# A fused attention and feed-forward layer: a new order on every engine, and other shares for VectorE and GpSimd

## What was changed

All instructions stay; the functions are the same too. The numbers in AT are new for nearly all steps, so that the order on every engine and on the DMA queue is another, and with it which step gets which bank of PSUM. HELPED is new as well. VectorE gives up one remainder of the mixed rows (mix_lo), one product step each of mul_QA and mul_QB, two remainders of queries (split_q_lo), and two remainders of the attention (attn_lo), counted net. It takes one step of mul_KB, one remainder of the squares (ksq_lo) and two of normalize. The other kinds keep their number of steps on each engine, some with other batches. Each shared step that VectorE gives up is GpSimd's. All 16 early fillers now stand in one row at the start, where three of them stood before the first exponentials.

```diff
 AT = {
...
-    "rope_add_q": [86, 173, 392, 789],
-    "split_q_lo": [106, 183, 493, 849],
-    "split_k_lo": [142, 286, 633, 972],
-    "recip": [479, 618, 818, 892, 1064, 1194, 1310, 1359],
-    "rows": [1364],
-    "B": [1376],
-    "R0": [99, 281, 673, 1347],
-    "R0+": [107, 287, 677, 1354],
-    "F0": [121, 455, 962, 1330],
-    "F0+": [125, 461, 966, 1351],
-    "F1": [133, 368, 970, 1332],
-    "F1+": [143, 373, 975, 1334],
-    "sum": [395, 437, 514, 587, 671, 802, 842, 871, 976, 1028, 1145, 1158, 1286, 1293, 1338, 1350],
-    "num_last": [1367],
-    "mul_QA": [81, 169, 370, 773],
-    "mul_QB": [77, 155, 344, 764],
-    "blank_q": [1, 147],
-    "blank_k": [0, 12],
-    "load_w": [2, 3, 6, 8, 47, 49, 56],
-    "load_trig": [9],
-    "turn": [195, 197, 198, 201, 205, 207, 213, 217, 220, 224, 228, 236, 240, 243, 249, 272, 284, 288, 296, 302,
...
-        1269],
-    "mask": [282, 303, 306, 341, 366, 388, 402, 408, 427, 453, 458, 463, 492, 518, 523, 533, 555, 590, 610, 624,
...
-        1312, 1328, 1336, 1339, 1344],
-    "warm": [5, 7, 10, 14, 16, 19, 21, 24, 27, 36, 39, 41, 45, 244, 257, 259, 1349, 1355, 1358, 1361, 1363, 1366,
-        1368, 1370, 1371, 1379, 1381, 1384, 1387, 1388, 1390, 1391, 1392, 1393, 1394, 1395, 1396, 1397],
...
+    "rope_add_q": [76, 172, 416, 744],
+    "split_q_lo": [112, 252, 446, 836],
+    "split_k_lo": [88, 359, 676, 899],
+    "recip": [482, 626, 874, 917, 1054, 1239, 1358, 1364],
+    "rows": [1365],
+    "B": [1355],
+    "R0": [104, 248, 651, 1322],
+    "R0+": [116, 254, 663, 1328],
+    "F0": [124, 437, 960, 1319],
+    "F0+": [132, 441, 963, 1320],
+    "F1": [146, 352, 1009, 1329],
+    "F1+": [160, 353, 1010, 1332],
+    "sum": [419, 473, 503, 552, 634, 717, 761, 766, 861, 987, 1073, 1099, 1166, 1210, 1295, 1341],
+    "num_last": [1398],
+    "mul_QA": [64, 163, 364, 735],
+    "mul_QB": [30, 151, 414, 711],
+    "blank_q": [3, 58],
+    "blank_k": [5, 282],
+    "load_w": [7, 13, 29, 32, 47, 94, 102],
+    "load_trig": [48],
+        "turn": [181, 189, 191, 196, 197, 201, 205, 210, 213, 214, 218, 226, 232, 236, 246, 253, 273, 280, 289, 292,
...
+        1234, 1261, 1262, 1267, 1268, 1270, 1277, 1285, 1287, 1288, 1293, 1296, 1301, 1307],
+        "mask": [287, 326, 348, 355, 403, 410, 417, 425, 431, 451, 463, 465, 470, 504, 506, 532, 541, 547, 570, 579,
...
+        1344, 1350, 1376, 1380, 1391],
+        "warm": [2, 10, 15, 18, 21, 24, 25, 31, 35, 37, 40, 45, 56, 59, 62, 66, 1330, 1331, 1333, 1334, 1336, 1342,
+        1349, 1354, 1356, 1360, 1361, 1368, 1369, 1371, 1372, 1375, 1377, 1381, 1383, 1385, 1386, 1390],
...
 }
...
 HELPED = {
-    "mix_lo": (0, 1),
+    "mix_lo": (0,),
     "blank_q": (),
     "blank_k": (0,),
-    "center": (0, 3, 8, 12),
-    "mul_QA": (0, 1),
-    "mul_QB": (0, 3),
+    "center": (1, 2, 12, 13),
+    "mul_QA": (0,),
+    "mul_QB": (1,),
     "mul_KA": (0,),
-    "mul_KB": (0,),
-    "normalize": (),
+    "mul_KB": (0, 2),
+    "normalize": (1, 6),
     "rope_add_q": (0, 1),
     "rope_add_k": (0,),
-    "split_q_lo": (0, 1, 2),
-    "split_k_lo": (3,),
-    "ksq_lo": (0, 3),
-    "y_gate": (1,),
-    "attn_lo": (0, 1, 2, 3, 6),
+    "split_q_lo": (0,),
+    "split_k_lo": (2,),
+    "ksq_lo": (0, 1, 3),
+    "y_gate": (3,),
+    "attn_lo": (0, 1, 5),
 }
```

More of the change, by code:

```diff
@@ L44 @@
 AT = {
[L45 to L48, removed]
-    "rope_add_q": [86, 173, 392, 789],
-    "rope_add_k": [131, 230, 599, 931],
-    "split_q": [91, 178, 454, 819],
-    "split_q_lo": [106, 183, 493, 849],
-    "split_k": [137, 252, 611, 957],
-    "split_k_lo": [142, 286, 633, 972],
[L55 to L68, removed]
-    "recip": [479, 618, 818, 892, 1064, 1194, 1310, 1359],
-    "spread": [541, 627, 852, 926, 1077, 1201, 1316],
@@ L71 @@
-    "spread_read": [562, 663, 899, 955, 1108, 1235, 1343],
-    "rows": [1364],
-    "B": [1376],
[L74 to L92, removed]
-    "R0": [99, 281, 673, 1347],
-    "R0+": [107, 287, 677, 1354],
-    "R1": [103, 237, 704, 1182],
-    "R1+": [117, 248, 708, 1186],
-    "F0": [121, 455, 962, 1330],
-    "F0+": [125, 461, 966, 1351],
-    "F1": [133, 368, 970, 1332],
-    "F1+": [143, 373, 975, 1334],
@@ L101 @@
[L101 to L107, removed]
-    "sum": [395, 437, 514, 587, 671, 802, 842, 871, 976, 1028, 1145, 1158, 1286, 1293, 1338, 1350],
-    "num": [460, 476, 521, 603, 761, 779, 820, 911, 1032, 1062, 1125, 1181, 1299, 1324, 1352],
@@ L139 @@
-    "turn": [195, 197, 198, 201, 205, 207, 213, 217, 220, 224, 228, 236, 240, 243, 249, 272, 284, 288, 296, 302,
[9 rows of a table removed]
-    "high": [232, 312, 380, 440, 501, 565, 650, 733, 811, 884, 944, 1045, 1092, 1167, 1219, 1276],
-    "low": [233, 315, 385, 446, 504, 567, 653, 736, 813, 887, 951, 1053, 1096, 1170, 1221, 1279],
-    "exp_pe": [253, 254, 256, 264, 269, 274, 275, 292, 295, 328, 332, 333, 334, 347, 349, 350, 359, 360, 364, 378,
[8 rows of a table removed]
-    "exp": [260, 266, 271, 276, 280, 285, 289, 299, 301, 335, 337, 342, 345, 352, 354, 357, 365, 369, 374, 386,
[8 rows of a table removed]
@@ L169 @@
-    "mask": [282, 303, 306, 341, 366, 388, 402, 408, 427, 453, 458, 463, 492, 518, 523, 533, 555, 590, 610, 624,
[7 rows of a table removed]
-    "copy": [372, 431, 491, 560, 644, 698, 816, 867, 971, 1023, 1113, 1149, 1227, 1289, 1335, 1348],
-    "send_hi": [235, 313, 383, 456, 506, 568, 654, 735, 814, 888, 947, 1051, 1097, 1169, 1222, 1280],
-    "send_lo": [238, 317, 390, 451, 511, 571, 658, 740, 817, 895, 961, 1057, 1104, 1176, 1230, 1283],
-    "blank_q": [1, 147],
-    "blank_k": [0, 12],
-    "blank_v": [4],
-    "spreads": [1284],
@@ L184 @@
-    "load_w": [2, 3, 6, 8, 47, 49, 56],
-    "load_trig": [9],
-    "load_bo": [52],
-    "w_hi": [20, 22, 32, 37, 48, 78, 79, 83],
-    "w_lo": [31, 35, 40, 44, 57, 89, 111, 138],
-    "shares": [33],
-    "wide": [53],
-    "bias": [84],
-    "bias_add": [105],
-    "read_QA": [68, 165, 327, 767],
-    "mul_QA": [81, 169, 370, 773],
-    "read_QB": [72, 144, 320, 719],
-    "mul_QB": [77, 155, 344, 764],
-    "read_KA": [93, 181, 403, 812],
-    "mul_KA": [97, 185, 470, 866],
-    "read_KB": [113, 210, 566, 908],
@@ L200 @@
-    "mul_KB": [120, 216, 573, 913],
-    "warm": [5, 7, 10, 14, 16, 19, 21, 24, 27, 36, 39, 41, 45, 244, 257, 259, 1349, 1355, 1358, 1361, 1363, 1366,
-        1368, 1370, 1371, 1379, 1381, 1384, 1387, 1388, 1390, 1391, 1392, 1393, 1394, 1395, 1396, 1397],
+    "aggr": [14, 78, 145, 467],
+    "rstd": [27, 41, 199, 464],
+    "T0": [61, 119, 244, 648],
+    "T1": [65, 111, 230, 650],
+    "rope_add_q": [76, 172, 416, 744],
+    "rope_add_k": [125, 327, 567, 888],
+    "split_q": [67, 207, 448, 857],
@@ new lines @@
+    "split_q_lo": [112, 252, 446, 836],
+    "split_k": [150, 334, 660, 941],
+    "split_k_lo": [88, 359, 676, 899],
+    "read_V0": [165, 243, 657, 937],
+    "read_V1": [83, 194, 743, 938],
+    "read_K0": [105, 208, 455, 868],
+    "read_K1": [106, 217, 647, 1059],
+    "square": [147, 240, 661, 1172],
+    "ksq_hi": [149, 333, 799, 1192],
+    "ksq_lo": [127, 338, 786, 1353],
+    "read_R0": [152, 267, 732, 1394],
+    "read_R1": [164, 263, 767, 1194],
+    "read_F0": [141, 459, 947, 1370],
@@ new lines @@
+    "read_F1": [157, 379, 977, 1367],
+    "load_y": [103, 475, 928, 1168],
+    "y_bias": [251, 561, 1103, 1392],
+    "y_gate": [258, 653, 1105, 1374],
+    "recip": [482, 626, 874, 917, 1054, 1239, 1358, 1364],
+    "spread": [548, 611, 746, 811, 1033, 1113, 1276],
+    "spread_read": [572, 640, 794, 821, 1069, 1167, 1297],
+    "rows": [1365],
+    "B": [1355],
+    "normalize_last": [1366],
+    "read_O0": [816, 1003, 1351, 1389],
+    "read_O1": [758, 1005, 1347, 1399],
+    "QA": [79, 135, 302, 757],
@@ new lines @@
+    "QA+": [84, 138, 304, 760],
+    "QB": [73, 155, 303, 721],
+    "QB+": [86, 156, 305, 726],
+    "KA": [80, 166, 397, 828],
+    "KA+": [91, 176, 398, 830],
+    "KB": [97, 193, 573, 902],
+    "KB+": [98, 195, 575, 909],
+    "V0": [107, 231, 591, 954],
+    "V0+": [120, 249, 597, 956],
+    "V1": [87, 158, 649, 957],
+    "V1+": [93, 161, 662, 959],
+    "K0": [96, 162, 478, 827],
+    "K0+": [100, 167, 479, 829],
+    "K1": [92, 177, 576, 1107],
+    "K1+": [99, 192, 577, 1108],
+    "R0": [104, 248, 651, 1322],
@@ new lines @@
+    "R0+": [116, 254, 663, 1328],
+    "R1": [110, 238, 691, 1202],
+    "R1+": [115, 250, 697, 1205],
+    "F0": [124, 437, 960, 1319],
+    "F0+": [132, 441, 963, 1320],
+    "F1": [146, 352, 1009, 1329],
+    "F1+": [160, 353, 1010, 1332],
+    "O0": [759, 1047, 1283, 1357],
+    "O0+": [763, 1053, 1289, 1363],
+    "O1": [729, 1048, 1284, 1346],
+    "O1+": [730, 1056, 1286, 1362],
+    "stats": [8, 9, 11, 12, 60, 70, 74, 75, 137, 139, 143, 144, 444, 456, 457, 458],
+    "center": [16, 19, 20, 26, 89, 90, 95, 113, 212, 215, 220, 224, 499, 592, 627, 632],
@@ new lines @@
+    "load_x": [0, 0, 51, 77, 131, 187, 241, 288],
+    "sum": [419, 473, 503, 552, 634, 717, 761, 766, 861, 987, 1073, 1099, 1166, 1210, 1295, 1341],
```

(54 more changed lines are left out.)

## What the kernel has to compute

```python
def layer(x, Wq, bq, Wk, bk, Wv, bv, Wo, bo, W_r, W_k, W_v, mu_r, mu_k):
    xn = layernorm(x)                                   # (32, 512, 256)
    # attention: 16 heads of width 16, causal
    Q, K, V = xn @ Wq.T + bq, xn @ Wk.T + bk, xn @ Wv.T + bv
    Q, K = rope(heads(Q)), rope(heads(K))
    scores = where(causal, einsum("bhqd,bhkd->bhqk", Q, K) / 4, -1e9)
    attn = merge(softmax(scores) @ heads(V)) @ Wo.T + bo
    # feed-forward: each token mixed with the one before it
    prev = concat([0, xn[:, :-1]], axis=1)
    xr, xk = mu_r * xn + (1 - mu_r) * prev, mu_k * xn + (1 - mu_k) * prev
    ffn = sigmoid(xr @ W_r) * (square(relu(xk @ W_k)) @ W_v)
    return x + attn + ffn
```

## Where the time went without the edit

| | before |
|---|---|
| time, median of 3 runs | 236.4 us (235.94 to 238.56) |
| the profiled execution, its span | 236.5 us (cores from 232.8 to 236.5) |
| TensorE busy | 228.2 us (96%) |
| VectorE busy | 193.0 us (82%) |
| ScalarE busy | 168.6 us (71%) |
| GpSimd busy | 139.1 us (59%) |
| chain of work that ended last | TensorE 70%, VectorE 19%, GpSimd 4% |

### Profiler output for the unedited kernel

The page is one execution under the profiler, slowest core; times in us unless marked ns, Lnnn a source line. Parts: engine busy times, 40 slices in busy tenths (PEclk is TensorE's granted clock), DMA queues, the critical chain, the costliest instruction groups (busy, mean ns, idle before and its releaser), DMA issues.

```text
span 236.5 us, 5262 instructions; the slowest of 8 cores (232.8 to 236.5 us)
## 1 busy us (share of the span) xinstructions
PE 228.2 (96%) x1742; PEld 156.0 (66%) x1742; DVE 193.0 (82%) x669; ACT 168.6 (71%) x300; POOL 139.1 (59%) x144
## 2 busy tenths in 40 slices
PE   5999999699999999999999999999999999999999
PEld 2468998477576666558587856677676566566664
DVE  7799897779999989887989994989989999850341
ACT  7667997627958496978778769668684989887200
POOL 8502027278696968369941486968578534674640
PEclk9999999979999999999999999999999999999999
DMA  5771689960658101017692031682922431101232
GB/s 114 241 194 50 150 189 200 203 107 2 193 125 223 37 16 40 17 45 201 157 245 44 5 109 51 193 222 81 228 59 74 130 109 31 46 25 34 75 112 89
DMA packets 20275, 26.42 MB, mean 112 GB/s; under 512 B 4248, under 2 KB 11160, under 8 KB 20248
## 3 DMA queue, kind: packets, MB, share of 16 engines
q1 hardware_dynamic: 19976, 25.95, 43.9%
q10 hardware_dynamic: 272, 0.14, 0.3%
HBM read 8.66 MB, written 2.33 MB: 46 GB/s over the span
## 4 chain that ended last, share of the span: by engine, by line
PE 70%; DVE 19%; POOL 4%; issue 4%; ACT 2%; POOLq 0%; ACTq 0%; DVEq 0%
PE ring_ps L641 21%; PE ring_ps L653 12%; DVE ring_ps L988 11%; PE av_ps L766 10%; PE ring_ps L749 8%; PE ring_ps L733 7%; PE av_ps L777 5%; PE ring_ps L676 5%; DVE mx L988 2%; POOL p_even L1136 2%; DVE k_stack L486 1%; PE ring_ps L808 1%; DVE mix L1056 1%; DVE xa_lo L1049 1%; PE ring_ps L793 1%
## 5 line engine op out<-in xcount | busy, mean ns | idle before, releaser
L988 DVE CUSTOM_DVE_ANT_0 ring_ps<-ring_ps,causal 128x128 f32<-128x128 f32 (+3 forms) x256 | 116.7, 518 | 11.3 <-PE ring_ps L733 11.0
L733 PE MATMUL ring_ps<-k_stack,q_stack 62*128 62x256 f32 (+2 forms) x256 | 51.2, 353 | 3.0 <-issue 2.5
L749 PE MATMUL ring_ps<-q_stack,k_stack 64*128 64x256 f32 (+2 forms) x256 | 48.9, 351 | 0.1
L749 PEld LDWEIGHTS ring_ps<-q_stack,k_stack 64*128 64x128 f32 x256 | 32.0, 185 | 14.9 <-issue 8.0
L733 PEld LDWEIGHTS ring_ps<-k_stack,q_stack 62*128 62x128 f32 x256 | 32.6, 186 | 13.7 <-issue 7.0
L836 ACT ACTIVATE p_first<-ring_ps 128x512 f32<-128x512 f32 x64 | 34.7, 602 | 8.4 <-PE ring_ps L749 5.4
L833 ACT ACTIVATE p_even<-ring_ps 128x512 f32<-128x512 f32 x64 | 35.3, 596 | 5.1 <-PE ring_ps L749 3.9
L988 DVE DVE_READ_ACCUMULATOR2_ANT mx<- 128x1 f32 x256 | 34.7, 135 | 0.0
L1136 POOL TENSOR_SCALAR_AFFINE_SELECT p_even<-p_even 128x512 f32<-128x512 f32 x32 | 21.9, 704 | 21.1 <-ACT p_even L833 21.0
L777 PE MATMUL av_ps<-causal 128*128 128x512 bf16 x76 | 20.8, 425 | 2.5 <-POOL xa_lo L1107 2.5
L1136 POOL TENSOR_SCALAR_AFFINE_SELECT p_first<-p_first 128x512 f32<-128x512 f32 x16 | 10.2, 637 | 19.0 <-ACT p_first L836 18.9
(11 more groups left out here) (155 smaller groups left out, 569.5 us busy)
## 6 DMA issues: line engine op xcount, KB each, us to landing
q_stack<-parts_q SPq DMA_DIRECT2D x24, 256.0 KB, 4.4
k_stack<-parts_k SPq DMA_DIRECT2D x24, 256.0 KB, 4.8
x_in<-in_x SPq DMA_DIRECT2D x8, 256.0 KB, 3.5
y<-in_x SPq DMA_DIRECT2D x4, 512.0 KB, 5.0
out_x<-y SPq DMA_DIRECT2D x8, 256.0 KB, 2.5
num<-av_sb SPq DMA_DIRECT2D x60, 32.0 KB, 2.0
rec<-rscratch SPq DMA_DIRECT2D x7, 256.0 KB, 3.2
trig_sb<-in_trig SPq DMA_DIRECT2D x1, 512.0 KB, 8.1
```

Source lines behind the costliest of these rows:

```text
L733: last = nc.tensor.matmul(bank[:, col:col + keys], q_stack[n % 2][rows, slot, P * qt:P * qt + P], k_stack[n % 2][rows, slot, 0:keys], star ...
L749: last = nc.tensor.matmul(exp_view(group, u, part)[:, h, :], k_stack[n % 2][rows, slot, P * kt:P * kt + P], q_stack[n % 2][rows, slot, q0: ...
L988: last = nc.vector.tensor_tensor_reduce(out=bank[:, col:col + keys], in0=bank[:, col:col + keys], in1=causal[:, S - keys:S], scale=1.0, sc ...
```

## Timing with the edit

Run time went up by 2.6%.

| | before | after |
|---|---|---|
| time, median | 236.9 us (4 runs, 235.9 to 238.6) | 243.7 us (4 runs, 243.0 to 244.4) |
| ratio to before | | 1.026 (95% interval 1.019 to 1.034) |
| profiled execution, span of its slowest core | 236.5 us | 241.6 us |
| TensorE busy, that core | 228.2 us | 229.7 us |
| VectorE busy | 193.0 us | 193.6 us |

What follows compares the result with a forecast made beforehand. The prediction took TensorE to bound the kernel nearly everywhere, with VectorE nearly full beside it. From 236.4 us it took 1.2 for gaps and 1.0 for VectorE's relief, nothing for the tail: 234.2 us, range 229.5 to 239.0.

Steps and rivals of the forecast that it cites:

- VectorE gives up 4.4 us of work: VectorE's shared steps: 8.4 us given up, 4.0 taken, 4.4 less; GpSimd needs 2.40 us where VectorE needs 1.21.
- The sign: Attention remainders on VectorE: two given up, counted at 0.99 us each within the 8.4 us.
- Gaps on TensorE close: TensorE from 30 to 50 us, busy for 17.5 of 20: the new order closes part of 2.5 us, gaining 1.2.
- A quarter of VectorE's relief reaches the end: VectorE, nearly full where it releases the banks of scores: a quarter of 4.4 us less work shortens the kernel, 1.0 us.
- The tail stays: After the last attention product, ending at 220.0 us: both orders put 18 feed-forward and gate products before it, nothing counted.
- The other side: GpSimd's shared steps take twice as long, masks queue, the end comes 3.5 us later, 240 us; slower by over 1%: 0.23.

## Review

### Why the prediction was wrong

The kernel got slower because VectorE and GpSimd block each other. The change let two long GpSimd instructions (the remainder of the mixed rows and the sum of residual and bias, 2.4 us each) begin just when VectorE does the two sums of the query rotation of batch 1. Where GpSimd begins first, even by only 0.02 us, the sums take 2.91 and 2.83 us instead of 0.68 each. This happened on five of the eight cores of the profiled execution; they are called locked here, and the others free. A wait that keeps GpSimd's instruction behind the sums, alone, brought the kernel from 243.7 to 236.5 us (the kernel before took 236.9 and 237.7 us beside them); a wait that puts it ahead of them put all eight cores at 237.0 to 241.6 us. Which cores are locked hangs on the input of batch 2, which the change loads later: with that load alone put back to its old place no core of the profiled execution was locked, and the kernel took 236.8 us beside 236.6 us of the kernel before.

The loss of a locked core, 240.4 us against 232.2 (medians of the five locked and three free cores of one execution), has two parts. TensorE's own idle time in the gap is 4.2 us. Within it the granted clock fell to 0.50, from about 47.2 to 54.0 us on one core, and TensorE was busy for the last 5 of these. With ten filler steps put into the gap the clock stayed at 1.00, and the two cores that were locked spanned 237.3 us, so that the clock costs about 3 us. That leaves 1 us, which wasn't isolated. The late input itself may be it: with the lock taken away by the wait, the three cores whose input came so late that GpSimd would have gone first span 233.8 us in the median, and the other five 232.3 us. The Trainium skill (TensorE: Matmul & The Clock Gate, "What's actually happening") says that the array's clock is gated by how busy TensorE has been; by that rule, the trace agrees, as every fall that was looked at comes after idle time of TensorE, though not all idle time brings one: in the kernel before, one core idled for 2.8 us at 45 us and kept 1.00.

Point by point, the prediction (234.2 us, 229.5 to 239.0):

- *VectorE gives up 4.4 us of work, GpSimd takes it at 2.40 us where VectorE needs 1.21.* This step failed: it lets the two engines run side by side at their own lengths, and puts nothing for one blocking the other. The 4.4 us were about right, in part by luck: on core 2 of either kernel, which is undisturbed, VectorE is busy for 188.3 us after and 193.2 before, but 1.5 us of the difference is one attention remainder that stood blocked before (2.17 us instead of 0.69) and is no longer. Each length was meant as that of an engine that has the path to itself, and the same moves put long GpSimd instructions beside VectorE instructions with two SBUF inputs. On a locked core that gave back 4.4 us at one place (5.7 us of sums instead of 1.4), and this place lay on the path.
- *The sign was there and was read as a price.* In the profile before, the attention remainder on VectorE had a mean of 992 ns, against 682 ns for another instruction of its size, and the prediction used 0.99 us as its cost. Its five instances had a minimum of 681, a median of 693 and a maximum of 1,872 ns. The view of the tile and the timeline, both of the kernel before, show why:

```profile
L464 DVE TENSOR_TENSOR low_parts<-rec,num x5: 681/693/1872, 127.8 to 223.6; 128x512 fp32r<-128x512 f32 x5
```

```profile
222.55 2.37 POOL L1144 TENSOR_TENSOR y<-y,bo_sb 128x1024 f32<-128x1024 f32 x1
...
223.05 0.62 DVE L1063 SCALAR_TENSOR_TENSOR act_sb<-act_sb,ring_ps 128x512 f32<-128x512 f32 x1
223.59 1.87 DVE L464 TENSOR_TENSOR low_parts<-rec,num 128x512 fp32r<-128x512 f32 x1
```

  Beside the same GpSimd instruction, the VectorE instruction that takes one input from PSUM (ring_ps) needs 0.62 us (its mean in this kernel is 0.67), and the one that takes both from SBUF ends 0.54 us after GpSimd does. A mean far above that of equal shapes can be a wait in some instances.
- *Gaps on TensorE close, 1.2 us.* With the lock taken away TensorE is busy for 19.9 of the 20 us from 30 to 50 us, where the kernel before had 17.5 on its slowest core. With the lock it opened wider, to 15.4. But the gap of before was not in the order as such: on core 2 of before TensorE was busy for 20.0 of these 20 us, and only the two slowest cores had the gap. On the slowest core TensorE resumed at 47.44 us, when the transfer of the key stack let GpSimd go on as well (47.50 us), so a late transfer is the likely cause; I had read a property of the order from the one core that the page shows.
- *A quarter of VectorE's relief reaches the end, 1.0 us.* Both gains together were forecast at 2.2 us. With the lock taken away by the wait, the new order is faster than before by 0.4% (0.1 to 0.7%), 0.9 us; with it taken away by the early input, by 0.2%, which isn't clear of the noise (-0.2 to 0.6%). So the sum was over twice too large, and how what is left divides between the terms was not measured.
- *The tail stays.* It did: from the last attention product to the end it is 16.5 us before and after.
- *The other side: masks queue behind GpSimd's longer steps, 240 us.* The time did go to that side, beyond the 240 us, but not that way: GpSimd is 2% of the chain that ended last, and the wait lay inside VectorE's instructions.

### What to carry to other kernels

When work moves between VectorE and GpSimd, look at what each runs beside, and not only at how long it is. List the VectorE instructions with two SBUF inputs on the critical path, and order them against long GpSimd instructions by a semaphore rather than leave it to a near tie: the wait used here cost GpSimd up to 1.4 us of idle time and gave back 7 us. Compare the cores of one execution before comparing two kernels: where one program spans 232 us on some cores and 240 us on others, the first difference between their timelines is the place to look for the cause.

### What the hardware showed that I had not expected

- A lead of 0.02 us of one engine over the other was worth 8 us per core, and it was the same on every locked core, so that it was no chance of the moment. A blocked instruction shows no idle time: VectorE stood at 7.00 busy us of 7.00 while it did 17 instructions instead of 31, so its waits don't appear in the view of waits either.
- The two engines take turns when both have work queued. GpSimd's second instruction, issued at 44.04 us, took 2.79 us instead of 2.39 because VectorE's first sum ran until 44.62 us, and VectorE's second sum then waited for GpSimd's. Neither engine got two turns in a row, so two long instructions cost two waits; with one of them moved back to VectorE, one sum was blocked (2.88 us) and the other was not (0.68 us).
- The cut clock outlasts the gap: TensorE was busy again at 49.0 us and had its full clock back at 54.0 us. In the kernel before, one core in the profiled execution had the same at a smaller scale (idle for 2.5 us before its scores, a mean clock of 0.993, 236.5 us), while another idled for 2.8 us at the same place, kept its clock at 1.00 and spanned 236.1 us.
